# The additive mask of windowed attention: written into PSUM by ScalarE in place of a mask product on TensorE

**Profile.** The page is one execution under the profiler, slowest core; times in us unless marked ns, Lnnn a source line. Parts: engine busy times, 40 slices in busy tenths (PEclk is TensorE's granted clock), DMA queues, the critical chain, the costliest instruction groups (busy, mean ns, idle before and its releaser), DMA issues. The chain is left out here.

```text
span 828.9 us, 16526 instructions; the slowest of 8 cores (823.2 to 828.9 us)
## 1 busy us (share of the span) xinstructions
PE 611.9 (74%) x5928; PEld 391.2 (47%) x5952; DVE 637.4 (77%) x1333; ACT 441.0 (53%) x938; POOL 477.4 (58%) x526
## 2 busy tenths in 40 slices
PE   3000066898999999898999999996636978697795
PEld 1000023556565656565665656564413445465463
DVE  3999957888889888989889898987568665653445
ACT  0010034776767687777767677875225656364221
POOL 3633878778787869687787878691044514320000
PEclk9555578999999999999999999998668799899798
DMA  5810000010241041105102410101023000000000
GB/s 127 215 18 0 0 1 23 25 29 18 58 121 46 2 137 43 45 25 155 36 11 66 113 45 2 47 3 44 1 71 100 1 1 1 1 2 1 1 1 13
DMA packets 34368, 34.14 MB, mean 41 GB/s; under 512 B 6512, under 2 KB 26736, under 8 KB 34288
## 3 DMA queue, kind: packets, MB, share of 16 engines
q1 hardware_dynamic: 33424, 32.49, 14.5%
q10 hardware_dynamic: 864, 0.61, 0.2%
HBM read 21.81 MB, written 0.26 MB: 27 GB/s over the span
## 5 line engine op out<-in xcount | busy, mean ns | idle before, releaser
L755 POOL TENSOR_TENSOR stack_rn<-stack_ss,all_neg_half 128x8 f32<-128x8 f32 x96 | 168.1, 1751 | 53.7 <-DVE stack_ss L994 52.9
L761 POOL TENSOR_TENSOR stack_t<-stack_qn,stack_sinq 128x256 f32<-128x256 f32 x192 | 144.0, 770 | 10.6 <-DVE stack_qn L999 8.9
L810 ACT COPY early_QT<-stack_tr_ps 64x256 f32<-64x256 f32 x192 | 70.4, 367 | 65.0 <-PE stack_tr_ps L876 63.4
L864 PE MATMUL stack_q_ps<-early_wqk,stack_XT 128*128 128x512 f32 x192 | 100.4, 626 | 4.5 <-DVE stack_qn L999 3.2
L994 DVE TENSOR_REDUCE stack_ss<-stack_sq 128x8 f32<-128x512 f32 x96 | 65.3, 680 | 15.6 <-ACT stack_sq L795 15.6
L999 DVE SCALAR_TENSOR_TENSOR stack_qn<-stack_rn,stack_q_ps 128x512 f32<-128x512 f32 x96 | 65.4, 682 | 8.1 <-POOL stack_rn L755 8.0
L1007 DVE TENSOR_TENSOR stack_t<-stack_qn,stack_cosq 128x512 f32<-128x512 f32 x96 | 66.2, 699 | 4.6 <-PE stack_tr_ps L876 3.4
L889 PE MATMUL stack_s_ps<-early_KT,early_QT 128*64 128x64 f32 x1536 | 56.1, 227 | 17.2 <-ACT early_PT L824 11.5
L853 PE MATMUL stack_y_ps<-all_first_ident,all_X 128*128 128x128 f32 x4 | 1.3, 441 | 89.8 <-SPq L724 88.9
L876 PE MATMUL stack_tr_ps<-all_first_ident,stack_t 128*128 128x128 f32 x384 | 61.4, 283 | 7.1 <-DVE stack_t L1011 3.8
L766 POOL TENSOR_TENSOR stack_t<-stack_t 128x512 f32<-128x512 f32 x36 | 49.8, 1384 | 21.6 <-DVE stack_t L1007 19.8
(11 more groups left out here) (323 smaller groups left out, 1505.3 us busy)
## 6 DMA issues: line engine op xcount, KB each, us to landing
stack_V<-stack_V SPq DMA_DIRECT2D x24, 384.0 KB, 3.5
early_wqk<-in_wqkv SPq DMA_DIRECT2D x12, 512.0 KB, 6.6
early_wv<-in_wqkv SPq DMA_DIRECT2D x6, 512.0 KB, 9.5
early_wo<-in_wo SPq DMA_DIRECT2D x6, 512.0 KB, 10.9
early_w<-in_w SPq DMA_DIRECT2D x6, 341.0 KB, 10.2
stack_V<-stack_V SPq DMA_DIRECT2D x24, 64.0 KB, 3.2
early_w<-in_w SPq DMA_DIRECT2D x6, 192.0 KB, 7.4
late_moe_w_g<-in_moe_w_g SPq DMA_DIRECT2D x1, 1024.0 KB, 9.9
```

Source lines behind the costliest of these rows:

```text
L755: pool.tensor_tensor(rn[:, n, :], ss[:, n, :], neg_half[:, 0:8], ALU.pow).then_inc(rn_made.sem, 1)
L761: last = pool.tensor_tensor(o, x, s, ALU.mult)
L810: copy(QT[rows, 2 * g:2 * g + 2, 4 * t:4 * t + 4, h, :], tr_ps[rows, 0:2, :].rearrange("p c (w x) -> p c w x", x=W))
L864: mm(bank(step, n)[:], hT(n % 2), wqk[:, p, n // 2].rearrange("p c n -> p (c n)"), start=True, stop=True) \
```

**Starting point.**

| | us |
|---|---|
| median of 3 runs (lowest, highest) | 830.38 (829.43, 831.38) |
| the profiled execution | 830.8 |
| its span on the slowest core, core 2 | 828.9 |
| spans of all cores | 823.2 to 828.9 |
| busy in the span: PE, DVE, POOL, ACT | 611.9, 637.4, 477.4, 441.0 |
| PE weight loads | 391.2 |
| score products, L889, 1536 of them | 56.1 |
| PT copies, L824, 96 of them | 55.5 |

**Reference program.**

```python
def local_attention(q, k, v):            # b=2, h=16, n=256, d=64, w=32
    bk2, bv2 = look(bk), look(bv)        # keys and values of the window before and of the own one
    mask = (it < jb) | (it > jb + w) | (jb == -1)
    sim = jnp.einsum('bhwie,bhwje->bhwij', bq, bk2) * QK_SCALE
    sim = jnp.where(mask, -jnp.finfo(sim.dtype).max, sim)
    attn = jax.nn.softmax(sim, -1)
    out = jnp.einsum('bhwij,bhwje->bhwie', attn, bv2)

def attn_layer(x, Wqkv, qs, ksc, Wo):
    q, k, v = jnp.split(x @ Wqkv, 3, -1)
    q, k = l2norm(q) * qs, l2norm(k) * ksc
    ...                                  # rotary tables on q and k
    return local_attention(q, k, v) @ Wo

def ffn_layer(x, g, bln, W1, b1, W2, b2):
    xn = (x - mu) / jnp.sqrt(var + 1e-05) * g + bln
    a, gate = jnp.split(xn @ W1 + b1, 2, -1)
    return a * gelu(gate) @ W2 + b2
```

**Modification.** ACT gets a new step, `mask`, which copies the mask table (bf16, SBUF) into the score bank (f32, PSUM) once the transposes have been copied out of it. PE waits for this step and adds the 32 score products onto what ACT wrote. The mask product on PE stays only for the first two groups of the first turn. The four transposes of a `pT` step are marked as one accumulation group instead of four. In ACT's order the new steps stand right behind the `pTkeep` that frees their bank: `mask` 2 and 3 behind `pTkeep` 0 and 1 of the same turn, `mask` 0 and 1 behind `pTkeep` 2 and 3 of the turn before.

```diff
--- before.py
+++ after.py
@@ -625,12 +625,12 @@
         qk_weights = lambda l: weights.qk_landed(l)
         ffn_weights = lambda l: weights.ffn_landed(l)
         (proj_made, sq_made, ss_made, rn_made, qn_made, t1_made, t2_made, added, pool_added, flip_made, qkT_kept,
-         v_made, v_kept, v_moved0, v_moved1, s_made, p_shifted, p_exp, p_scaled, pT_made, pT_kept,
+         v_made, v_kept, v_moved0, v_moved1, masked, s_made, p_shifted, p_exp, p_scaled, pT_made, pT_kept,
          o_made, oT_kept, y_made, x_added, xf_made, var_made, rstd_made, xn_made, xnT_made, xnT_kept,
          up_made, gelu_made, hh_made, fy_made, x_done, top_made, sum_step, f_step), sig2 = m.signals(
             proj_made=CHUNKS, sq_made=CHUNKS, ss_made=CHUNKS, rn_made=CHUNKS, qn_made=CHUNKS, t1_made=CHUNKS,
             t2_made=CHUNKS, added=CHUNKS - len(POOL_ADDS), pool_added=len(POOL_ADDS), flip_made=CHUNKS, qkT_kept=CHUNKS,
-            v_made=4, v_kept=4, v_moved0=16 * 2, v_moved1=16 * 2, s_made=SPLITS, p_shifted=SPLITS, p_exp=SPLITS,
+            v_made=4, v_kept=4, v_moved0=16 * 2, v_moved1=16 * 2, masked=SPLITS, s_made=SPLITS, p_shifted=SPLITS, p_exp=SPLITS,
             p_scaled=SPLITS, pT_made=SPLITS, pT_kept=SPLITS, o_made=PARTS, oT_kept=PARTS, y_made=1, x_added=1,
             xf_made=1, var_made=1, rstd_made=1, xn_made=HALVES, xnT_made=1, xnT_kept=1, up_made=NF, gelu_made=NF,
             hh_made=NF, fy_made=1, x_done=1, top_made=SPLITS, sum_step=2 * SPLITS, f_step=2 * HALVES)
@@ -654,6 +654,7 @@
             "flip": (10.129, 15.878, 19.127, 23.439, 26.364, 29.903, 33.056, 37.439),
             "keep": (10.785, 17.235, 20.261, 24.065, 26.990, 30.529, 35.044, 38.179),
             "scores": (25.223, 26.800, 40.869, 42.882),
+            "mask": (14.343, 16.088, 39.686, 40.853),
             "shift": (29.443, 33.282, 42.696, 45.247),
             "move": (32.526, 37.855),
             "exp": (34.042, 36.053, 44.164, 48.432),
@@ -810,6 +811,12 @@
                         copy(QT[rows, 2 * g:2 * g + 2, 4 * t:4 * t + 4, h, :],
                              tr_ps[rows, 0:2, :].rearrange("p c (w x) -> p c w x", x=W))
                     copy(KT[:, 2 * g:2 * g + 2, W + t * P:W + (t + 1) * P], tr_ps[:, 2:4, :]).then_inc(qkT_kept.sem, 1)
+                elif step == "mask":
+                    act.wait_ge(*pT_kept(i, n - 1))
+                    if i == 0 and n < HALVES:
+                        act.sem_inc(masked.sem, 1)
+                    else:
+                        copy(s_ps[n % 2][:], mask[:, n % 2]).then_inc(masked.sem, 1)
                 elif step == "exp":
                     act.wait_ge(*p_shifted(i, n + 1))
                     nc.scalar.activation(pr[:, n, :], pr[:, n, :], ACT.Exp).then_inc(p_exp.sem, 1)
@@ -878,9 +885,9 @@
                 elif step == "scores":
                     o, t = divmod(n, HALVES)
                     pe.wait_ge(*qkT_kept(i, 4 * o + 4))
-
-                    pe.wait_ge(*pT_kept(i, n - 1))
-                    mm(s_ps[t][:], identb[:], mask[:, t], start=True, stop=False, skip_group_check=True)
+                    pe.wait_ge(*masked(i, n + 1))
+                    if i == o == 0:
+                        mm(s_ps[t][:], identb[:], mask[:, t], start=True, stop=False, skip_group_check=True)
                     for c in range(4):
                         for j in range(2):
                             for s in range(2):
@@ -893,7 +900,8 @@
                 elif step == "pT":
                     pe.wait_ge(*p_scaled(i, n + 1))
                     for c in range(4):
-                        last = flip(s_ps[n % 2][:, c * P:(c + 1) * P], pr[:, n, c * P:(c + 1) * P], ident[:])
+                        last = mm(s_ps[n % 2][:, c * P:(c + 1) * P], pr[:, n, c * P:(c + 1) * P], ident[:], start=(c == 0), stop=(c == 3),
+                                  is_transpose=True, skip_group_check=True)
                     last.then_inc(pT_made.sem, 1)
                 elif step == "pv":
```

**Predicted.** TensorE (93% busy) and VectorE (88%) were taken to bound the kernel together. Per turn -0.76 + 0.25 + 0.30 = -0.2 us, over 12 turns -2.4 us, gave 828.0 us, with 8 chances in 10 for 820.5 to 836.0 us.

**After the run.** Slower: a run takes 1.0% more time than it did.

| | before | after |
|---|---|---|
| median of the timed runs, us | 830.3 | 845.0 (lowest 837.35) |
| the profiled execution, us | 830.8 | 838.66 |
| its span on the slowest core, us | 828.9 (core 2) | 836.6 (core 0) |
| spans of all cores, us | 823.2 to 828.9 | 829.9 to 836.6 |
| busy in the span: PE, DVE, POOL, ACT | 611.9, 637.4, 477.4, 441.0 | 611.5, 647.3, 477.9, 466.6 |

The change makes the kernel slower: ratio 1.0103, 95% interval [1.0074, 1.0133], about 9 us. The median of all runs after holds executions in which the cores of a die had a lower TensorE clock; the ratio leaves them out and rests on the executions of 837.35, 838.66 and 840.77 us.

The account below looks back on a forecast made before the run.

Parts of the forecast that it names:

- What bounds the kernel: In the layer stack, TensorE (93% busy) and VectorE (88%) bound together; fixed instruction orders pass any engine's delay to the others.
- Added work: On ACT, 46 copies of 128x512, each about 0.59 us as for the copy out of y_ps; 2.4 us per turn.
- ACT's room: Within each turn, ACT has the added 2.4 us in total, but not at every place.
- The third group of scores: At scores 2, an ACT copy of 0.59 us and a hand-over come first; scores and DVE's reduction some 0.25 us later.
- The output product 0.3 us later: Second half of the turn: mask 0 overfills ACT's 0.41 us gap, mask 1 precedes the OT copies; output 0.3 us later.
- 0.76 us given back: On PE ahead of the feed-forward chain, mask products 0 and 1 give back 0.38 us each, 0.76 us together.
- The sum: Per turn -0.76 + 0.25 + 0.30 = -0.2 us; over 12 turns -2.4 us, giving 828.0 us.
- The way to the other side: Later PT, QT and square copies on ACT delay DVE: +0.4 us per turn, 835 us; slower by over 0.2%: 0.36.
- The range: For the whole kernel's time, 8 chances in 10 for 820.5 to 836.0 us.

**Why the prediction was wrong.**

The main cause of the measured outcome, 1.0103 times the time before (about 9 us), is a contention of VectorE (DVE) with GpSimd (POOL) that the change set off by a small delay, and that stood in no term of the prediction. The layer stack is worked off in 12 overlapping turns; a steady turn, measured from one addition to x to the next, took 37.89 us before and 38.19 us after. In each turn DVE multiplies a chunk of q and k by the cosine table (both inputs in SBUF) while POOL adds the cosine and the sine product of another chunk (both in SBUF as well). Before, DVE began 0.17 us ahead and took 0.69 us. The mask copies made DVE's operation start 0.28 us later, behind POOL's, and it took 1.74 us. When POOL's sum was made to wait for DVE, with every mask copy left on ACT, the steady turn went from 38.19 to 37.69 us and the ratio from 1.0103 to 1.0026: this one pair of instructions costs 0.50 us in each turn, about 6 us in all (0.77% of the time; the two intervals leave 0.4 to 1.2%), the greater part of the loss. The same wait in the kernel before changed nothing (37.88 against 37.89 us per turn). The 0.50 us belong to a contention in every turn: in the kernel before, one core had it once, after a delay of 0.29 us whose origin is not known (cosine product 1.66 us), and the distance that followed was only 0.06 us longer than on the other cores.

The Trainium skill, page "SBUF — State Buffer", section "SBUF: two separate sides", says that DVE and GpSimd share one pair of SBUF ports as an exclusive lock, which a DVE operation with two SBUF inputs contends for against a GpSimd operation that reads SBUF, and that the first to start keeps it for its whole instruction. The trace agrees in order and, within 0.15 us, in size: 0.69 and 1.66 us when DVE is first, 1.26 and 1.74 us when POOL is first, 0.69 and 1.27 us when they don't overlap. The second to start ends 1.14 us (POOL) or 0.55 us (DVE) after the first has ended, 0.13 and 0.14 us less than its time alone.

The steps of the prediction:

- What bounds the kernel: TensorE and VectorE together, in fixed orders. The runs fit it for VectorE: 1.05 us more on it cost 0.50 us per turn, so about half of it reached the end.
- Added work: 46 mask copies on ACT of 0.59 us each, read across from a copy out of PSUM. They took 0.59 us.
- ACT's room: that ACT has the 2.4 us per turn in total, but not at every place. Right. With the mask copies of the first two groups of scores (0 and 1) put where ACT waits 2.86 us for TensorE, and all 46 still made, the turn was 37.45 us, 0.44 us below that of before.
- The third group of scores (scores 2) some 0.25 us later, since a copy on ACT stands ahead of it: measured 0.27 us. In the 1.00 us for which PE was said to stand idle there before lies the mask product itself, whose record is missing (its weight load is at 339.39 us), so 0.59 us on ACT stand in place of 0.38 us on PE. On PE the delay did not last. The mask product ahead of scores 3 was gone too, which the sum had left out, and when the next product (softmax times V) began only 0.05 us were left (344.26 against 344.21). DVE's work on the scores stayed 0.22 us late (344.43 against 344.21), which cost nothing visible: with only copies 0 and 1 moved and copies 2 and 3 left, the turn was shorter than before.
- The output product 0.3 us later: measured 0.28 us at the addition to x that follows.
- 0.76 us given back in the second half by mask products 0 and 1: PE gained some of it, scores 1 began 0.26 us earlier than before (362.49 against 362.75) though the addition to x was 0.28 us later. It was then waited away: PE waited 0.32 us for the normalization, which stood behind the long cosine product on DVE, and the transposes ahead of the feed-forward part came 0.13 us later than before (363.96 against 363.83).
- The sum, -0.2 us per turn and 828.0 us: wrong as a forecast, since +0.30 us per turn was measured. With the contention taken away the turn was 0.20 us below that of before, just the sum; since two of its terms did not measure as put down (the delay of scores 2 did not last on PE, and the gain of mask product 3 was left out), that agreement is partly luck. The step that failed is the tacit one that an instruction on DVE keeps its duration when it moves by 0.28 us against POOL's.
- The way to the other side, +0.4 us per turn by later copies on ACT and 835 us: the size was near and the side right, but the reason was not ACT's copies as such. A product of 0.38 us on TensorE, put ahead of the output product of the kernel before with no mask copy on ACT, reversed the same two instructions (cosine product 1.63 to 1.67 us, turn 38.2 us, ratio 1.0051).
- The range ended at 836.0 us; the three executions that the ratio rests on took 837.4 to 840.8 us. Beyond the steady turns there is a second effect that nothing in the prediction had: PE standing still in the product of softmax and V until a packet of its code came, during the load of weights. It made the turn between the fourth and the fifth addition to x up to 4.0 us longer on six of eight cores, 1.0 us in the mean, and since the metric is the slowest core, the largest counts. Before, no core had it. With PE's code padded to its old length by waits that cost nothing, none of the six cores read had it at that place. That it is the packet is shown by the time: on all 20 cores of three kernels that stood still there, for 0.1 to 4.3 us, PE went on 2.2 to 2.6 us after the packet began. That the packet is late because the weight load holds it up is inferred from their coincidence, and was not tried by taking the load away.
- A third, small one: in the last turn, with no other turn to fill the gap, the wait for the mask copies stands in series. Scores 3 began 0.7 us later against the transposes ahead of them on all eight cores (3.36 us after them on core 2, 2.64 before).

What stays open: the mean span of the cores in the profiled executions grew by 7.1 us, of which the turns' steady growth is 3.0 and the standstill 1.0. The last turn grew by 1.0 us, 0.7 of it by the mask copies in series. The part behind the stack grew by 1.6 us and the part up to the first addition to x by 0.5 us; these two vary between cores by up to 4.4 us within one execution of the kernel before, and no run isolated what moved them. With both the contention and the standstill taken away (the wait on POOL and the padded code together) no ratio came out; over the 16 cores with a granted clock of at least 0.88 the mean span was 825.0 us, against 826.0 us for the kernel before. The change also marks the four transposes of the softmax as one group; that was not tried alone, and these transposes took 280 ns each before and after.

**What to carry to other kernels.**

When a change moves one engine by a few tenths of a microsecond against another, look in the trace for pairs of overlapping VectorE and GpSimd operations with SBUF inputs, and read which of them starts first and by how much; a margin of 0.17 us was worth 0.50 us per turn here. A copy that is free in total must be placed in a gap of the engine's own order: two copies moved back by four to six microseconds in the order of steps made a turn 0.74 us shorter (38.19 to 37.45 us). And a group whose mean grew while its median stayed is a sign of a collision; look at its maximum.

**What the runs showed of the hardware.**

- A GpSimd sum of two 128x512 tables in SBUF takes 1.27 us alone and 1.66 us when a DVE product with two SBUF inputs started 0.17 us earlier; the DVE product takes 0.69 us alone and 1.74 us when the sum started 0.07 us earlier.
- ACT writes a 128x512 bf16 table into a PSUM bank as f32 in 0.59 us, the time of its copies the other way, and TensorE adds onto it.
- Taking 5,888 bytes out of TensorE's code, 0.7%, moved the place where it waits for a packet of code: in the kernel with copies 0 and 1 moved, one core stood still for 3.92 us inside a row of 32 small products, and went on 2.2 us after the start of the 16 KB packet (306.34 to 308.55 us). The trace shows this wait only as idle time that nothing ended ("issue").
